# Another order at the start of the matmul stream: the column table on the token queue, the selection table late, fillers and the first turn ahead of the table products

## The chip, the cores and the metric

One Trainium2 chip, all 8 cores. Each core runs the same program on its own input. The metric is the device time in microseconds of the slowest core. No core waits for another one.

## What is computed

A hybrid layer on a residual stream x of 4 x 512 x 128 tokens, in float32: a Mamba-like block, an expert block, attention over 16 heads and the same expert block again, each on the layer-normed stream and added to it. Only the start of the first block matters here:

```python
x = L0_attn_a_hidden
x = x + attn_a(layernorm(x), W_in, conv_w, conv_b, W_dt, b_dt, A_log, D, W_out, g_in, g_out)
x = x + ffn(layernorm(x), ...);  x = x + attn_b(layernorm(x), ...);  x = x + ffn(layernorm(x), ...)

# attn_a
h = rms(hidden, g_in)
proj = h @ W_in.T                      # z | x | B | C | dt_raw
x = silu(causal_conv(proj_x, conv_w, 4 taps) + conv_b)
dt = softplus((dt_raw @ W_dt.T + b_dt).mean over the 32 channels of a head)
# then a chunked scan over the sequence with decays exp(cumsum(-exp(A_log) * dt)), a gate, rms and W_out
```

## The kernel before

Each core owns 64 positions of the four sequences and computes what they need of the earlier ones. Its 2,048 tokens (zeros ahead of the sequence's start) lie in 16 tiles of 128; tiles 0 to 3 are the first group (the first half-tiles and the core's own tokens), loaded and normalized as groups of four. Nothing is planned by a tool: five engines each run a hand-written list in order, and semaphores tie them.

The causal convolution and the input projection are one product: for each of four taps the x part of W_in is scaled by that tap (`wtap`), and a tile of tokens shifted by the tap is multiplied with it. Float32 values are split into a rounded leading part and a remainder (HI, LO), so each product is three matmuls. The step sizes need a small weight matrix `Wc`: W_in's dt rows times `Wm`, which is W_dt averaged over the 32 channels of each head; `bm` is the bias averaged in the same way.

TensorE's list at the start (block.tensor, from L1324), in order:
- two products that spread the row of taps over all partitions (L1329), which wait for the row `taps`;
- a wait for the column table `cols` and the table products of `Wm` (L1335, four records), into the bank `small`;
- seven fillers on the identity (`keep_busy`, L1295, fourteen records), whose results nobody reads;
- `turn(0)` and `turn(1)` (L1183): four transposes each of the normalized tokens of group 0 and 1, into turnA and turnB;
- the product of `Wc` (L1343), for which `Wm` has to be copied, and the table products of `bm` (L1346);
- `first_tile()` (L1303): twelve products of one tile, in the order in which their operands come; then `conv_tile(0, 1)` with the step sizes between its taps (L1188 and L1220), further tiles, the difference products of the decay masks (L1366), and so on.

The other engines' lists that bear on it:
- SyncE's queue issues two token groups, `wx` (the x part of W_in), `rows`, `conv_bias`, two more token groups and the large weights. ScalarE's own queue issues `taps`, `cols`, `win_dt` and `bias`.
- ScalarE copies `Wm` out of PSUM, rounds the convolution bias into `brow`, scales the tokens of group 0 (L534), rounds two taps, copies turn(0) as the halo and own rows (`hP`), rounds turn(1) (`hT`), rounds the other two taps, copies `Wc` and `bm`, then `hown` and the shifted halves.
- VectorE makes statistics of the groups (L757), the tap weights (L816) and the normalized rows of group 1 (L774), then the remainders: of two taps, of half of turn(0), of half of turn(1), of the other taps, and so on; L843 is the remainder of `brow`.
- GpSimd makes constants, among them `sel_r`, a selection table for the expert shares (L397 to L403, first read by the first expert block), then the inverse roots of the variances (`power`, L376), the offsets of group 0 (L410), and later the four decay masks (L441) that the difference products read.

Of the kernel before, what the change touches and what calls it, by code (L numbers as in the profile page):

```python
# [8 lines left out]
ALU = mybir.AluOpType  # L9
ACT = mybir.ActivationFunctionType  # L10
AX_X = mybir.AxisListType.X
F32 = mybir.dt.float32
F32R = mybir.dt.float32r

P = 128
# [16 lines left out]
DI, H, DS, TAPS = 256, 8, 64, 4  # L32
HD, KI, NPAIR, PAD = DI // H, DI // P, H * DS // P, TAPS - 1
E, F = 8, 128
# [49 lines left out]
def hybrid_layer(nc, x_win, cols_d, taps_d, rows_d, bias_d, wx_d, wdt_d, wzbc_d, wo_d, att_d, gu_d, dn_d, db_d, out):  # L84
    with ExitStack() as ctx:
# [15 lines left out]
        pS = bank("small")  # L101
# [3 lines left out]
        cols = sb("cols", [P, NCOL])  # L105
        rows = sb("rows", [P, NROW])
        bias = sb("bias", [1, NBIAS])
        conv_bias = sb("conv_bias", [P, DI])
        wx = sb("wx", [P, DI])
        win_dt = sb("win_dt", [H, DM])  # L110
# [7 lines left out]
        def col(name):  # L118
            return cols[:, COLS[name][0]:COLS[name][1]]
# [5 lines left out]
        ident = sb("ident", [P, P])  # L125
# [6 lines left out]
        headmean = sb("headmean", [P, H // KI])  # L132
        bar = sb("bar", [P, E, E])
        sel_r = sb("sel_r", [P, E, P], F32R)
# [6 lines left out]
        brow = sb("brow", [CH, NBIAS], F32R)  # L141
        Wm = sb("Wm", [H, H])
# [106 lines left out]
        sel_made, zeroed = sems("sel_made zeroed")  # L249
# [90 lines left out]
        @block.sync  # L340
        def _(sp):
            for g in range(2):
                sp.dma_start(x[:, 4 * g:4 * g + 4, :], x_win[:, 4 * g:4 * g + 4, :]).then_inc(x_in[g], 16)
            sp.dma_start(wx[:, :], wx_d).then_inc(wx_in, 16)
            sp.dma_start(rows[:, :], rows_d.partition_broadcast(P)).then_inc(row_in, 16)
            sp.dma_start(conv_bias[:, :], bias_d[0:DI].partition_broadcast(P)).then_inc(row_in, 16)
            for g in range(2, NG):
                sp.dma_start(x[:, 4 * g:4 * g + 4, :], x_win[:, 4 * g:4 * g + 4, :]).then_inc(x_in[g], 16)
            sp.dma_start(wzbc[:, :], wzbc_d).then_inc(wzbc_in, 16)
            sp.dma_start(gu_raw[:, :, :], gu_d).then_inc(gu_in, 16)  # L350
            sp.dma_start(WoT[:, :, :], wo_d).then_inc(wo_in, 16)
            sp.dma_start(wdn[:, :, :], dn_d).then_inc(dn_in, 16)
            for at in (0, E, TWICE, TWICE + E):
                sp.dma_start(db[at:at + E, :], db_d).then_inc(db_in, 16)
            sp.dma_start(attw[:, :], att_d).then_inc(att_in, 16)

            sp.wait_ge(xk_ready, 1)
            sp.dma_start(out[:, 0, :], xk[:, 3, 0, :]).then_inc(out_done, 16)
            sp.wait_ge(out_done, 16 * NOWN)

        @block.gpsimd
        def _(pool):
            steps = [0]

            def link(ins):
                steps[0] += 1
                ins.then_inc(pool_step, 1)
                pool.wait_ge(pool_step, steps[0])
# [25 lines left out]
                ins = pool.memset(half_tiles(tap)[:, :, 0:NB, 0:PAD - tap].bitcast(F32), 0.0)  # L394
            ins.then_inc(heads_zero, 1)
            pool.memset(brow[:, :].bitcast(F32), 0.0).then_inc(heads_zero, 1)
            link(pool.memset(sel_r[:, :, :].bitcast(F32), 0.0))  # L397
            for at in (0, E):
                ins = pool.affine_select(out=sel_r[:, :, :], in_=sel_r[:, :, :].bitcast(F32), compare_op=ALU.not_equal,
                                         fill=1.0, base=-at, pattern=[[-1, E], [0, P]], channel_multiplier=1)  # L400
                if at == 0:
                    link(ins)
            ins.then_inc(sel_made, 1)  # L403
            power(lr[:, 0:4], lv[:, 0:4], 4, (ln_var, ln_rstd), 1)

            def offsets(k, g):
# [53 lines left out]
            pool.memset(wp[:, :, :, :, :].bitcast(F32), 0.0).then_inc(zeroed, 1)  # L460
            pool.memset(wT[:, :].bitcast(F32), 0.0).then_inc(zeroed, 1)
            pool.memset(down_bias[:, :].bitcast(F32), 0.0).then_inc(zeroed, 1)

            pool.wait_ge(xb_ready, 4)
            for g in range(2):
# [43 lines left out]
        @block.scalar  # L509
        def _(act):  # L510
            act.dma_start(taps_row, taps_d.unsqueeze(0)).then_inc(taps_in, 16)
            act.dma_start(cols[:, :], cols_d).then_inc(col_in, 16)
            act.dma_start(win_dt[:, :], wdt_d).then_inc(dt_in, 16)
            act.dma_start(bias[:, :], bias_d.unsqueeze(0)).then_inc(bias_in, 16)

            def copy(dst, src, done, scale=1.0):
                return act.activation(dst, src, ACT.Copy, scale=scale).then_inc(done, 1)  # L517
# [1 line left out]

            act.preload_act_table_set("natural_log_exp_and_others")  # L520

            act.wait_ge(wm_psum, 1)
            copy(Wm[:, :], pS[0:H, 0:H], wm_made)
            act.wait_ge(bias_in, 16)
            act.wait_ge(heads_zero, 2)

            copy(brow[0:1, 0:DI], bias[:, 0:DI], brow_hi)

            def scaled(k, g):

# [7 lines left out]
            def rounded_taps(half):  # L538
                act.wait_ge(wtap_made, 2 - half)
                k = slice(half * TAPS // 2, (half + 1) * TAPS // 2)  # L540
                copy(WxT[:, HI, k, :], wtap[:, k, :], wtap_hi)
# [2 lines left out]
            act.wait_ge(hT_psum, 1)  # L544
            act.wait_ge(col_in, 16)
            copy(hP[:, HI, PAD, :], pT[0][:, :], h0_hi, col("gin"))

            def rounded(g):
                act.wait_ge(hT_psum, g + 1)
# [1 line left out]
                copy(hT[:, HI, :, at:at + P], pT[g % 2][:, :].rearrange("p (b l) -> p b l", b=NB), hT_hi, col("gin"))  # L551

            rounded(1)
            rounded_taps(0)
            act.wait_ge(wc_psum, 1)
            act.activation(Wc[:, HI, :], pS[:, H:2 * H], ACT.Copy)
            copy(bm[:, :], pS[:, 2 * H:3 * H], wc_hi)

            act.wait_ge(h0_lo, 2)
            copy(hown[:, :], pT[0][:, TOK:], hown_ready, col("gin"))  # L560

            for tap in range(PAD):
                n = CH - (PAD - tap)
# [617 lines left out]
        def _(pe):  # L1181
# [14 lines left out]
            def turn(g):  # L1196
                if g in (0, 3):
                    pe.wait_ge(h_scaled, g // 3 + 1)
                else:
                    pe.wait_ge(h_ready, g)  # L1200
                if g == 2:
                    pe.wait_ge(h0_lo, 2)
                    pe.wait_ge(hown_ready, 1)
                if g == 3:
                    pe.wait_ge(hT_ready, 1)
                for i in range(4):
                    ins = turned(pT[g % 2][:, i * P:(i + 1) * P], h[:, 4 * g + i, :])
                ins.then_inc(hT_psum, 1)
# [83 lines left out]
            def keep_busy(n, weights, rows, where=pZ[0]):  # L1292

                for _ in range(n):
                    pe.matmul(where[:, 0:rows.shape[1]], weights, rows, start=True, stop=True)  # L1295
# [31 lines left out]
            for half in (1, 0):  # L1327
                c = slice(half * TAPS * DI // 2, (half + 1) * TAPS * DI // 2)
                pe.matmul(pX[half][:, :], ones_r[0:1, :].bitcast(F32), taps_row[:, c], start=True,  # L1329
                          stop=True).then_inc(taps_psum, 1)  # L1330
            pe.wait_ge(col_in, 16)
            n = H // KI
            wdt = col("wdt").rearrange("p (k r) -> p k r", k=KI)
            for k in range(KI):
                ins = pe.matmul(pS[0:H, k * n:(k + 1) * n], wdt[:, k, :], headmean[:, :], start=True, stop=True)  # L1335
            ins.then_inc(wm_psum, 1)
            pe.wait_ge(ident_made, 1)
            keep_busy(7, ident[:, :], ident[:, :])
            turn(0)
            turn(1)  # L1340
            pe.wait_ge(dt_in, 16)
            pe.wait_ge(wm_made, 1)
            pe.matmul(pS[:, H:2 * H], win_dt[:, :], Wm[:, :], start=True, stop=True)  # L1343
            for k in range(KI):
                at = COLS["bdt"][0] + k
                ins = pe.matmul(pS[:, 2 * H + k * n:2 * H + (k + 1) * n], cols[:, at:at + 1].to_broadcast([P, P]),  # L1346
                                headmean[:, :], start=True, stop=True)
            ins.then_inc(wc_psum, 1)
            first_tile()
            conv_tile(0, 1, group=0)  # L1350
            pe.wait_ge(hT_ready, 1)
# [357 lines left out]
```

## Time and profile before

| | us |
|---|---|
| median of 3 runs | 113.27 (113.14 to 113.95) |
| the profiled execution | 113.05 |
| span of its slowest core (core 1) | 111.3 |
| spans of all cores | 108.8 to 111.3 |
| TensorE busy in that span | 101.7 (91%) |
| VectorE, ScalarE, GpSimd busy | 77.9, 54.8, 34.6 |

All times are from the start of a core's span. A busy TensorE need not run at its peak: how long its products take has to be read beside it. In chains and timelines a row stands for several instructions of one kind (x4), and its length runs from the first one's start.

### The profile page before, as it was taken

To read this page: it belongs to the slowest core of one execution; us is meant where nothing else is said; L and a number is where in the kernel's file an instruction comes from. 1 tells how busy PE (TensorE), PEld (TensorE's weight loads), DVE (VectorE), ACT (ScalarE), POOL (GpSimd) and SP (SyncE) were. 2 spreads that over 40 slices of the span, in tenths; PEclk is the share of its full clock that TensorE was granted. 3 is DMA by queue.
4 is the path that set the end of the run, shared out by engine and by line. 5 is a ranking of instruction groups with operands and counts; after the bars stand their busy time and mean duration, and the time that the engine had idled before them with its cause. 6 is when DMAs were issued, how large, how long until landed. Compare 5 with 4: busy or idle time off the path is not lost.

```text
span 111.3 us, 2296 instructions; the slowest of 8 cores (108.8 to 111.3 us)
## 1 busy us (share of the span) xinstructions
PE 101.7 (91%) x849; PEld 91.0 (82%) x849; DVE 77.9 (70%) x235; ACT 54.8 (49%) x129; POOL 34.6 (31%) x69
## 2 busy tenths in 40 slices
PE   0759999999999999999999899999999969999991
PEld 0409899998998986788979689899989968789990
DVE  0259689979898999993175865699536784567962
ACT  0408369972661997305424434998034001179900
POOL 6983072879900802204200340014140001200320
PEclk9999999999999999999999999999999999999999
DMA  2975998300000000000000000000000000000001
GB/s 49 98 147 151 267 296 312 125 6 3 3 0 6 0 0 0 0 6 0 0 0 6 0 0 0 0 9 0 0 0 0 6 0 0 0 0 0 6 0 47
DMA packets 2255, 4.29 MB, mean 39 GB/s; under 512 B 538, under 2 KB 1218, under 8 KB 2116
## 3 DMA queue, kind: packets, MB, share of 16 engines
q1 hardware_dynamic: 1936, 4.04, 14.0%
q10 hardware_dynamic: 308, 0.11, 0.4%
q8 instruction: 7, 0.11, 0.4%
q14 instruction: 4, 0.03, 0.1%
HBM read 4.01 MB, written 0.13 MB: 37 GB/s over the span
## 4 chain that ended last, share of the span: by engine, by line
PE 69%; DVE 17%; DMA 6%; issue 3%; ACT 1%; ACTq 0%; DVEq 0%
PE stateEven L1295 8%; PE convB L1188 7%; DMA cols<-in_cols 6%; PE convA L1188 6%; PE small L1551 3%; PE stateOdd L1551 3%; DVE xc L887 3%; PE convC L1188 3%; PE convC L1452 2%; PE stateEven L1268 2%; PE small L1220 2%; PE stateOdd L1188 2%; PE convA L1303 2%; PE small L1183 1%; DVE xc L884 1%
## 5 line engine op out<-in xcount | busy, mean ns | idle before, releaser
L376 POOL TENSOR_TENSOR lr<-lv,minus_half 128x1 f32<-128x1 f32 (+1 forms) x10 | 7.5, 755 | 19.7 <-DVE lv L1003 15.6
L1295 PE MATMUL stateEven<-WxT 128*128 128x256 f32 x59 | 9.2, 296 | 0.0
L496 POOL TENSOR_SCALAR xc<-xc 128x512 f32<-128x512 f32 x4 | 3.3, 814 | 18.4 <-ACT xc L694 18.4
L1295 PEld LDWEIGHTS stateEven<-WxT 128*128 128x128 f32 x59 | 7.8, 193 | 0.2
L757 DVE BATCH_NORM_STATS2 bst<-x 128x6 f32<-128x128 f32 x16 | 3.5, 280 | 6.3 <-DMA x<-in_x 6.3
L1188 PE MATMUL convA<-WxT,hT 128*128 128x256 f32 x48 | 7.8, 293 | 0.0
L1188 PEld LDWEIGHTS convA<-WxT,hT 128*128 128x128 f32 x48 | 6.4, 189 | 0.0
L1074 DVE TENSOR_TENSOR xc<-xc,xs 128x512 f32<-128x512 f32 (+1 forms) x10 | 5.7, 583 | 0.3
L1188 PE MATMUL convB<-WxT,hT 128*128 128x256 f32 x36 | 5.5, 295 | 0.0
L1329 PE MATMUL convB<-xs,ones_r 1*128 1x512 f32 x2 | 2.0, 1122 | 3.4 <-DMA xs<-in_taps 3.4
L1551 PE MATMUL small<-wdn,xc 128*128 128x128 f32 x32 | 4.9, 275 | 0.0
L1551 PE MATMUL stateOdd<-wdn,xc 128*128 128x128 f32 x32 | 4.9, 275 | 0.0
L441 POOL TENSOR_TENSOR A<-laR,tri 128x512 fp32r<-128x512 f32 x4 | 4.5, 1161 | 0.8 <-DVE laR L859 0.8
L1188 PEld LDWEIGHTS convB<-WxT,hT 128*128 128x128 f32 x36 | 4.7, 189 | 0.1
L1551 PEld LDWEIGHTS stateOdd<-wdn,xc 128*128 128x128 f32 x32 | 4.2, 192 | 0.0
L1551 PEld LDWEIGHTS small<-wdn,xc 128*128 128x128 f32 x32 | 4.2, 192 | 0.0
L467 POOL TENSOR_TENSOR M<-M,tri 128x512 f32<-128x512 f32 x2 | 2.5, 1288 | 5.4 <-DVE xc L807 5.4
L1188 PE MATMUL convC<-WxT,wgu 128*128 128x256 f32 x24 | 4.0, 299 | 0.0
L376 POOL TENSOR_TENSOR yrs<-yv,minus_half 128x1 f32<-128x1 f32 x2 | 1.1, 562 | 9.3 <-DVE yv L987 9.3
L517 ACT ACTIVATE Zs<-stateEven,cols 128x256 f32<-128x256 f32 x2 | 0.9, 475 | 6.2 <-PE stateOdd L1287 4.5
L930 DVE TENSOR_TENSOR xs<-xc,dec 128x256 f32<-128x256 f32 x2 | 0.8, 425 | 4.4 <-ACT xc L623 4.4
L1268 PE MATMUL stateEven<-xs,h 128*128 128x256 f32 (+1 forms) x12 | 3.7, 404 | 0.0
(347 smaller groups left out, 307.4 us busy)
## 6 DMA issues: line engine op xcount, KB each, us to landing
x<-in_x SPq DMA_DIRECT2D x4, 256.0 KB, 8.3
gu_raw<-in_gu SPq DMA_DIRECT2D x1, 1024.0 KB, 13.6
wzbc<-in_wzbc SPq DMA_DIRECT2D x1, 640.0 KB, 13.7
wdn<-in_dn SPq DMA_DIRECT2D x1, 512.0 KB, 10.0
attw<-in_att SPq DMA_DIRECT2D x1, 256.0 KB, 7.1
wx<-in_wx SPq DMA_DIRECT2D x1, 128.0 KB, 7.1
conv_bias<-in_bias SPq DMA_DIRECT2D x1, 128.0 KB, 9.4
WoT<-in_wo SPq DMA_DIRECT2D x1, 128.0 KB, 11.6
```

The costliest lines, as they stand in the source:

```text
L376: pool.tensor_tensor(dst, src, minus_half[:, 0:n], ALU.pow).then_inc(done[1], 1)
L441: pool.tensor_tensor(A2[:, a, g, :, :, :], parity(laR[:, a, :].bitcast(F32), g).unsqueeze(3).to_broadcast([P, NOWN, NPAIR, CH]), tri[:, :] ...
L467: pool.tensor_tensor(M[:, g, :, :], M[:, g, :, :], tri[:, :].unsqueeze(1).to_broadcast([P, NOWN * NPAIR, CH]), ALU.mult).then_inc(M_ready, 1)
L496: pool.tensor_scalar(up[:, e, :], up[:, e, :], GLU_LIMIT + 1.0, 1.0 - GLU_LIMIT, ALU.min, ALU.max).then_inc(clip_ready, 1)
L757: ins = dve.bn_stats(bst[:, i, :], x[:, i, :])
L887: ins = dve.scalar_tensor_tensor(fir_rows(u), fir_bank(u)[:, 1 + tap:1 + tap + SPAN], tap_col(k, tap), fir_rows(u), ALU.mult, ALU.add)
L1074: dve.tensor_tensor(av[:, e, c], up[:, e, c], gl[:, e, c], ALU.mult).then_inc(av_ready, 1)
L1188: ins = pe.matmul(dst, left(a), right(b), start=start and n == 0, stop=stop and n == 2, skip_group_check=shared_bank)
L1220: ins = pe.matmul(pS[:, P + 2 * H * i:P + 2 * H * (i + 1)], tokens(a, i, PAD), Wc[:, :, :].rearrange("p a h -> p (a h)"), start=a == HI, s ...
L1268: ins = pe.matmul(sum_bank(b), h[at:at + k, i, :], xs[at:at + k, i, :], start=n == 0, stop=i >= NT - NB, skip_group_check=True)
L1295: pe.matmul(where[:, 0:rows.shape[1]], weights, rows, start=True, stop=True)
L1551: ins = pe.matmul([pZ[1], pS][t][:, 0:DM], av[:, e, t * P:(t + 1) * P], wdn[:, e, :], start=False, stop=e == E - 1)
```

## The change

The column table `cols` leaves ScalarE's queue and is issued third on SyncE's, behind the first two token groups. GpSimd builds `sel_r` after the zeroed tiles of the middle of the kernel instead of ahead of the inverse roots. On TensorE the fillers and turn(0) move ahead of the wait for `cols`; all eight table products (`Wm` and `bm`) follow turn(0), under one semaphore, and turn(1) follows them; the product of `Wc` stays behind turn(1). On ScalarE the copy of `Wm` moves behind the copy of turn(0), the second half of the taps is rounded ahead of turn(1) instead of behind it, and the rounding of the bias row moves behind `hown`.

```diff
@@ -341,6 +341,7 @@
         def _(sp):
             for g in range(2):
                 sp.dma_start(x[:, 4 * g:4 * g + 4, :], x_win[:, 4 * g:4 * g + 4, :]).then_inc(x_in[g], 16)
+            sp.dma_start(cols[:, :], cols_d).then_inc(col_in, 16)
             sp.dma_start(wx[:, :], wx_d).then_inc(wx_in, 16)
             sp.dma_start(rows[:, :], rows_d.partition_broadcast(P)).then_inc(row_in, 16)
             sp.dma_start(conv_bias[:, :], bias_d[0:DI].partition_broadcast(P)).then_inc(row_in, 16)
@@ -394,13 +395,6 @@
                 ins = pool.memset(half_tiles(tap)[:, :, 0:NB, 0:PAD - tap].bitcast(F32), 0.0)
             ins.then_inc(heads_zero, 1)
             pool.memset(brow[:, :].bitcast(F32), 0.0).then_inc(heads_zero, 1)
-            link(pool.memset(sel_r[:, :, :].bitcast(F32), 0.0))
-            for at in (0, E):
-                ins = pool.affine_select(out=sel_r[:, :, :], in_=sel_r[:, :, :].bitcast(F32), compare_op=ALU.not_equal,
-                                         fill=1.0, base=-at, pattern=[[-1, E], [0, P]], channel_multiplier=1)
-                if at == 0:
-                    link(ins)
-            ins.then_inc(sel_made, 1)
             power(lr[:, 0:4], lv[:, 0:4], 4, (ln_var, ln_rstd), 1)
 
             def offsets(k, g):
@@ -460,6 +454,13 @@
             pool.memset(wp[:, :, :, :, :].bitcast(F32), 0.0).then_inc(zeroed, 1)
             pool.memset(wT[:, :].bitcast(F32), 0.0).then_inc(zeroed, 1)
             pool.memset(down_bias[:, :].bitcast(F32), 0.0).then_inc(zeroed, 1)
+            link(pool.memset(sel_r[:, :, :].bitcast(F32), 0.0))
+            for at in (0, E):
+                ins = pool.affine_select(out=sel_r[:, :, :], in_=sel_r[:, :, :].bitcast(F32), compare_op=ALU.not_equal,
+                                         fill=1.0, base=-at, pattern=[[-1, E], [0, P]], channel_multiplier=1)
+                if at == 0:
+                    link(ins)
+            ins.then_inc(sel_made, 1)
 
             pool.wait_ge(xb_ready, 4)
             for g in range(2):
@@ -509,7 +510,6 @@
         @block.scalar
         def _(act):
             act.dma_start(taps_row, taps_d.unsqueeze(0)).then_inc(taps_in, 16)
-            act.dma_start(cols[:, :], cols_d).then_inc(col_in, 16)
             act.dma_start(win_dt[:, :], wdt_d).then_inc(dt_in, 16)
             act.dma_start(bias[:, :], bias_d.unsqueeze(0)).then_inc(bias_in, 16)
 
@@ -519,12 +519,6 @@
 
             act.preload_act_table_set("natural_log_exp_and_others")
 
-            act.wait_ge(wm_psum, 1)
-            copy(Wm[:, :], pS[0:H, 0:H], wm_made)
-            act.wait_ge(bias_in, 16)
-            act.wait_ge(heads_zero, 2)
-
-            copy(brow[0:1, 0:DI], bias[:, 0:DI], brow_hi)
 
             def scaled(k, g):
 
@@ -544,6 +538,9 @@
             act.wait_ge(hT_psum, 1)
             act.wait_ge(col_in, 16)
             copy(hP[:, HI, PAD, :], pT[0][:, :], h0_hi, col("gin"))
+            act.wait_ge(wm_psum, 1)
+            copy(Wm[:, :], pS[0:H, 0:H], wm_made)
+            rounded_taps(0)
 
             def rounded(g):
                 act.wait_ge(hT_psum, g + 1)
@@ -551,13 +548,16 @@
                 copy(hT[:, HI, :, at:at + P], pT[g % 2][:, :].rearrange("p (b l) -> p b l", b=NB), hT_hi, col("gin"))
 
             rounded(1)
-            rounded_taps(0)
             act.wait_ge(wc_psum, 1)
             act.activation(Wc[:, HI, :], pS[:, H:2 * H], ACT.Copy)
             copy(bm[:, :], pS[:, 2 * H:3 * H], wc_hi)
 
             act.wait_ge(h0_lo, 2)
             copy(hown[:, :], pT[0][:, TOK:], hown_ready, col("gin"))
+            act.wait_ge(bias_in, 16)
+            act.wait_ge(heads_zero, 2)
+
+            copy(brow[0:1, 0:DI], bias[:, 0:DI], brow_hi)
 
             for tap in range(PAD):
                 n = CH - (PAD - tap)
@@ -1328,24 +1328,23 @@
                 c = slice(half * TAPS * DI // 2, (half + 1) * TAPS * DI // 2)
                 pe.matmul(pX[half][:, :], ones_r[0:1, :].bitcast(F32), taps_row[:, c], start=True,
                           stop=True).then_inc(taps_psum, 1)
+            pe.wait_ge(ident_made, 1)
+            keep_busy(7, ident[:, :], ident[:, :])
+            turn(0)
             pe.wait_ge(col_in, 16)
             n = H // KI
             wdt = col("wdt").rearrange("p (k r) -> p k r", k=KI)
             for k in range(KI):
-                ins = pe.matmul(pS[0:H, k * n:(k + 1) * n], wdt[:, k, :], headmean[:, :], start=True, stop=True)
-            ins.then_inc(wm_psum, 1)
-            pe.wait_ge(ident_made, 1)
-            keep_busy(7, ident[:, :], ident[:, :])
-            turn(0)
-            turn(1)
-            pe.wait_ge(dt_in, 16)
-            pe.wait_ge(wm_made, 1)
-            pe.matmul(pS[:, H:2 * H], win_dt[:, :], Wm[:, :], start=True, stop=True)
+                pe.matmul(pS[0:H, k * n:(k + 1) * n], wdt[:, k, :], headmean[:, :], start=True, stop=True)
             for k in range(KI):
                 at = COLS["bdt"][0] + k
                 ins = pe.matmul(pS[:, 2 * H + k * n:2 * H + (k + 1) * n], cols[:, at:at + 1].to_broadcast([P, P]),
                                 headmean[:, :], start=True, stop=True)
-            ins.then_inc(wc_psum, 1)
+            ins.then_inc(wm_psum, 1)
+            turn(1)
+            pe.wait_ge(dt_in, 16)
+            pe.wait_ge(wm_made, 1)
+            pe.matmul(pS[:, H:2 * H], win_dt[:, :], Wm[:, :], start=True, stop=True).then_inc(wc_psum, 1)
             first_tile()
             conv_tile(0, 1, group=0)
             pe.wait_ge(hT_ready, 1)
```

## Rows read from the trace of the kernel before

**Rows 1.** Spans and granted clock of the cores (three of eight).
```profile
core 0: 108.8 us, clock 1.000
core 1: 111.3 us, clock 1.000
...
core 7: 110.9 us, clock 1.000
```

**Rows 2.** Chain that ended last, core 1, 0 to 17 us: start, us, what.
```profile
1.32 7.18 DMA cols<-in_cols
...
8.55 0.25 PE small L1335 x4
8.80 3.29 PE stateEven L1295 x14
12.09 0.85 PE turnA L1183 x4
12.94 0.85 PE turnB L1183 x4
...
14.31 0.55 PE small L1346 x4
14.87 1.69 PE convA L1303 x12
16.55 0.36 PE convA L1188 x3
```

**Rows 3.** The same chain of core 7.
```profile
6.99 3.29 PE stateEven L1295 x14
...
11.13 0.85 PE turnB L1183 x4
...
12.50 0.94 PE small L1346 x4
13.45 2.77 PE convA L1303 x12
16.21 0.51 PE convA L1188 x3
```

**Rows 4.** The same chain of core 0.
```profile
6.95 3.25 PE stateEven L1295 x14
10.20 0.54 PE turnA L1183 x4
...
14.15 0.35 PE convA L1188 x3
```

**Rows 5.** The same chain of core 3, its first turn.
```profile
10.18 0.89 PE turnA L1183 x4
```

**Rows 6.** Timeline of core 1, 6 to 12 us: start, us, engine, line, operation.
```profile
5.19 1.91 PE L1329 MATMUL convA<-xs,ones_r 1*128 1x512 f32 x2
5.77 1.09 POOL L399 TENSOR_SCALAR_AFFINE_SELECT sel_r<-sel_r 128x1024 fp32r<-128x1024 f32 x1
...
6.97 1.03 POOL L376 TENSOR_TENSOR lr<-lv,minus_half 128x4 f32<-128x4 f32 x1
8.15 0.20 POOL L410 TENSOR_TENSOR nm<-nmu,lr 128x4 f32<-128x4 f32 x1
...
8.91 0.41 ACT L517 ACTIVATE brow<-bias 1x256 fp32r<-1x256 f32 x1
9.23 1.63 ACT L534 ACTIVATE h<-x,nm,lr 128x128 f32<-128x128 f32 x4
...
10.95 1.11 DVE L774 TENSOR_SCALAR h<-x,mv,lr 128x128 f32<-128x128 f32 x4
```

**Rows 7.** Timeline of core 1, 12 to 18 us: the rounding of turn(1).
```profile
13.83 0.69 ACT L517 ACTIVATE hT<-turnB,cols 128x512 fp32r<-128x512 f32 x1 [0.17 <-PE turnB L1183]
```

**Rows 8.** Busy time in a stretch, core 1: us, PE, PEld, DVE, ACT, POOL, clock, DMA.
```profile
18.00:22.00 4.00, 4.00 (x36) 3.96 (x35) 3.82 (x24) 3.88 (x13) 2.81 (x4) 1.00 0.47 183
```

**Rows 9.** Timeline of core 1, 24 to 32 us, GpSimd: the masks.
```profile
23.10 4.52 POOL L441 TENSOR_TENSOR A<-laR,tri 128x512 fp32r<-128x512 f32 x4 [0.85 <-DVE laR L859]
```

**Rows 10.** Timeline of core 1, 24 to 32 us, TensorE: the second difference product.
```profile
27.77 0.70 PE L1366 MATMUL turnB<-A,after_half_r 128*128 128x512 f32 x2
```

## The prediction

> **What bounds the kernel now.** I read the spans of the cores first, then each core's chain of work that ended last over its first 17 us, and last the timelines of the engines. The slowest core, core 1, sets the time: 111.3 us of span, 113.05 us for the profiled execution, so 1.75 us lie around the span [rows 1]. The reader is to see that the cores differ only in their start. The first product of the first whole convolution tile (L1188) begins at 16.55 us on core 1, 14.15 on core 0 and 16.21 on core 7 [rows 2 to 4]; from there to the end they need 94.75, 94.65 and 94.69 us. So the change is worth what it does to that one moment on the slowest core, plus what it makes late behind it.
>
> On core 1 the chain up to there is a transfer and then TensorE. The column table lands at 8.50 us, four small table products take 0.25, fourteen filler passes 3.29, turn(0) and turn(1) 0.85 each, then the other table products and the first tile (L1303) [rows 2]. The tap rows were spread by 7.10 (5.19 + 1.91) [rows 6], so TensorE stood idle for 1.4 us.
>
> The second thing to see is TensorE's pace. The granted clock reads 1.000 for the whole of every core [rows 1], so the pace has to be read from durations. Four turns take 0.85 us on core 1 and 0.54 on core 0; the twelve products of the first tile take 2.77 us on core 7, while core 0 does three such products in 0.35, or 1.40 for twelve [rows 2 to 4]. The ratio is about two, that of the levels 1.2 and 2.4 GHz. When does it rise? On core 0 by the end of the fillers: its first turn is fast already. On core 1 only after both turns: they take 0.85 each, and the four products at 14.31 are the first fast ones (0.55, against 0.94 on core 7). On core 7 fillers, both turns and the table products passed without a rise, and the whole first tile ran at the lower pace. A slow first turn is found on five of the eight cores, namely 1, 3, 4, 6 and 7; one more of them stands in [rows 5].
>
> **The change, part by part** (core 1's times).
>
> Fillers ahead of the column wait: they start at 7.10 instead of 8.80 and end at 10.39. That is 1.70 us earlier, the whole possible gain.
>
> Turn(0) needs the scaled tokens. Today ScalarE begins them at 9.23, behind the weight-table copy and the bias row (8.91); its offsets were ready at 8.35 (8.15 + 0.20) [rows 6]. With the two copies gone it begins at 8.4 and ends, 1.63 later, at 10.03. GpSimd's power today starts at 6.97, right behind the selection table (5.77 + 1.09 = 6.86) [rows 6]; moving the table away gives between 0 and 0.5 us, I take 0, since 10.03 is already covered by the fillers. If that cover were gone (scaling unchanged, 10.86), turn(0) would lose 0.5 us. So turn(0) runs 10.39 to 11.24 at the lower pace.
>
> The table products now all stand between the turns: 0.25 for the first four, and for the four of the bias table 0.55 to 0.94 by pace [rows 2, 3]. They end at 12.04 to 12.43. Turn(1) needs VectorE's normalized rows, ready at 12.06 (10.95 + 1.11) [rows 6], and nothing in the change makes the tokens land sooner. So it ends between 12.95 and 13.28, against 13.79: of 1.70 us, 0.5 to 0.85 are left.
>
> ScalarE's order there (halo copy, weight table, taps) is done by about 12.8, so rounding the taps first costs nothing: the late thing is turn(1). Its rounding takes 0.69 and ended at 14.52 (13.83 + 0.69) [rows 7]; it will end at 13.7 to 14.0. From there to L1188 it was 2.03 us (16.55 - 14.52), VectorE's subtractions and the end of the first tile, unchanged in kind. At the upper pace L1188 starts at 15.7 to 16.05.
>
> The bias row (0.41 on ScalarE [rows 6]) moves behind the own-rows copy, and VectorE's subtraction queued behind it waits for it. From there both engines are full (3.82 and 3.88 of 4.00 us in 18 to 22 us [rows 8]), so what GpSimd waits for comes later by about as much: its four masks end at 27.62 (23.10 + 4.52) [rows 9], and TensorE's second difference product starts at 27.77 [rows 10], with no room. This takes back between 0 and 0.41; I take 0.3, as the masks stand nearest. If TensorE itself is late, it costs nothing.
>
> The column table, 27.5 KB, queues behind the tokens. It lands at 8.50 today and is needed at 11.24: 2.7 us of room. The selection table is built after 30 us on GpSimd and is first needed by the experts, far later. Both at zero.
>
> At the upper pace the sum is 113.05 - (0.5 to 0.85) + 0.3 = 112.5 to 112.85.
>
> **The pace** is where I differ from that sum. Today fillers and both turns stand back to back, 4.99 us on core 1 (8.80 to 13.79), and five cores needed more than the fillers and turn(0). The change cuts this run after turn(0), 4.14 us in, by eight products of four columns each. Core 7 shows that such products do not bring the rise, and that after a miss the next chance is the first tile: there it rose about 3.0 us in. A miss costs this: first tile from 13.75 to 14.05, plus 2.77, ends at 16.5 to 16.85 instead of 15.7 to 16.05; behind it each microsecond at the lower pace loses half of one. From below nothing more (rise as on core 7); from above as long again as core 7 needed, 3.0 us, so 1.5 lost. L1188's effective start is then 16.5 to 18.35 against 16.55 today: 0 to 1.8 us worse. The slowest of several cores that miss counts, so I take the upper part, +1.4, and no give-back, as TensorE is late itself: 113.05 + 1.4 = 114.45, rounded 114.5.
>
> The Trainium skill ("TensorE: Matmul & The Clock Gate", Part 4: PE-mode transpose) says that transposes do not count as busy for the clock in the way matmuls do. By it the gap that matters would be fillers' end to first tile, 12.09 to 14.87 now and 10.39 to about 13.75 after, longer on every core, and the sum would be the missed one, 114.5 or more. Whether the trace agrees is open: core 7's two turns brought no rise, core 1's did come before one.
>
> **The rivals.**
>
> A, the other side: the rise still comes in time on every core, since the run begins 1.7 us earlier. For it: cores 0, 2 and 5 needed little more than the fillers. Against: the five others. It decides from the point where no core enters L1303 slow. Time 112.5 to 112.85, or 112.0 if the give-back is hidden and turn(1) follows at the upper pace.
>
> B, the change does not do what it says: the start only trades an idle wait for products in front of turn(1). It ends at 13.28 or, with tokens landing a little later, 13.5, and the bias row takes 0.4: 113.0 to 113.2.
>
> C, the column table lands late: behind 512 KB of tokens it would have to slip by over 2.7 us to matter, and each further microsecond delays turn(1) by as much. Against it: VectorE normalizes the second token group from 10.95 on, so the queue's tokens are down before the 11.24 at which the table is needed. 115 or more.
>
> **How the numbers follow.** About 1% is what a measurement of this kernel can tell from no change; against the median of 113.27 the bounds are 112.14 and 114.40. The profiled 113.05 lies 0.22 below that median, well inside its runs (113.14 to 113.95).
> If each of the five exposed cores misses with 1 in 4, none does with 0.75 to the fifth, 0.24. So the forecast, a miss on some core, gets 0.57 of the rest (some misses will fall on cores with slack), of it 0.46 above 114.40 and 0.11 below; its own range is 113.6 to 115.4. A gets 0.26, of it 0.09 under 112.14; B 0.13, all within 1%; C 0.04, all slower. Faster 0.09, same 0.11 + 0.17 + 0.13 = 0.41, slower 0.50. The range leaves out about 0.1 on each side, A's fast end and C with the longest misses: 112.3 to 115.4.
>
> **What would show it.** Right: fillers start within 0.1 us of the last tap product on all cores, turn(0) by 10.5; the slowest core runs L1303 in about 2.8 us and its L1188 products start slow. The end stays about 94.7 us behind L1188 where that is fast, and further where it is slow. Wrong: L1303 takes about 1.7 to 1.9 us on every core and the spans fall together to 110.5 to 111 (A); a wait for the column table ahead of the table products (C); turn(1) waiting for VectorE's rows at the upper pace would say that the products are no bound at all. The bias step is right if the second difference product starts later behind L1188 than the 11.2 us of core 1 (27.77 - 16.55).

## The result, and the profile after

| | before | after |
|---|---|---|
| median, timed side by side (5 executions each) | 113.36 us (113.14 to 116.37) | 115.62 us (114.85 to 115.78) |
| ratio after to before, 95% interval | | 1.0166 (1.0124 to 1.0208) |
| profiled execution | 113.05 | 115.78 |
| span of its slowest core | 111.3 (core 1) | 114.1 (core 2) |
| fastest core of that execution | 108.8 | 109.4 |

The kernel became slower by 1.2 to 2.1%. Applied to the 113.27 us of the front, the ratio gives 115.15. The ratios here and below leave out executions in which a die ran at a lower clock or that stand over 1.5% above the fastest of their kernel; one core whose clock rises late can put an execution there, so where that matters the medians over all executions are told too.

The spans of the cores after, beside [rows 1]:

```profile
core 1: 113.2 us, clock 1.000
core 2: 114.1 us, clock 1.000
...
core 4: 113.3 us, clock 1.000
core 5: 112.0 us, clock 1.000
...
core 7: 109.4 us, clock 1.000
```

Before, all cores lay within 2.5 us; now four of them stand apart at 112.0 to 114.1, and again the clock column says 1.000 for each. The chain that ended last on core 2 answers to [rows 2 to 4] (start, us, what):

```profile
6.70 3.29 PE stateEven L1295 x14
9.99 0.85 PE turnA L1183 x4
...
11.02 0.95 PE small L1341 x4
11.97 0.95 PE turnB L1183 x4
...
13.74 2.90 PE convA L1303 x12
16.65 0.64 PE convA L1188 x3
```

The fillers start right behind the tap products, as the change meant. But the first tile takes 2.90 us, the slow 2.77 of core 7 before [rows 3] and not the 1.69 of core 1 [rows 2]. TensorE's timeline of core 2 shows how long the lower pace lasts (start, us, engine, line, operation):

```profile
19.50 0.99 PE L1188 MATMUL convA<-WxT,hT 128*128 128x256 f32 x3
...
23.66 0.60 PE L1188 MATMUL convB<-WxT,hT 128*128 128x256 f32 x3
```

The same three products take 0.99 us until after 20 us and 0.60 from 23.66 on. From L1188's start in the timeline to the end core 2 needs 97.66 us, the undisturbed cores of the same execution 95.5 and core 1 of before 94.91. So 2.1 to 2.75 us of the slowest core's 2.8 us (114.1 against 111.3) are the pace. The upper figure is the likelier one: in start_held below, which has neither of the two small losses told further on, the three cores with as late a rise need 97.58 to 97.75.

Cores 1 and 4 are late for another reason. Core 1's chain:

```profile
0.79 6.03 DMA x<-in_x
...
6.85 0.88 DVE bst L757 x4
...
9.84 0.69 ACT h L528 x2
...
11.54 1.11 PE turnA L1183 x4
...
15.56 2.90 PE convA L1303 x12
18.46 0.43 PE convA L1188 x2
```

Its first tokens landed at 6.82, so turn(0) could not start before 11.54, and the fillers had ended 1.2 us earlier; then it missed the rise too.

Cores 0, 3, 6 and 7 run the first tile in 1.82 us. Two small losses show there, where the pace hides nothing. Every core of before needs 94.8 to 95.0 us from L1188's start in the timeline to the end, these four 95.5. The first loss, core 7 after, timeline of several engines:

```profile
13.93 0.53 PE L1188 MATMUL convA<-WxT,hT 128*128 128x256 f32 x3
...
14.09 0.40 ACT L517 ACTIVATE brow<-bias 1x256 fp32r<-1x256 f32 x1
...
14.53 0.42 DVE L843 TENSOR_TENSOR brow<-bias,brow 1x256 fp32r<-1x256 f32 x1 [0.38 <-ACT brow L517]
...
18.39 0.36 PE L1220 MATMUL small<-Wc,hT 128*128 128x16 f32 x2 [0.21 <-DVE dt L792]
...
25.60 0.71 PE L1365 MATMUL turnB<-A,after_half_r 128*128 128x512 f32 x2
```

VectorE waits 0.38 us for the bias row behind `hown`, and TensorE then 0.21 for VectorE at 18.39. The second difference product starts 11.67 us behind L1188 (25.60 - 13.93). In before's timeline of core 1 it was 11.38 (27.77 [rows 10] less the start of this row):

```profile
16.39 0.52 PE L1188 MATMUL convA<-WxT,hT 128*128 128x256 f32 x3
```

The second loss, the last VectorE step ahead of the decays, core 3 after and then core 3 before:

```profile
30.19 2.33 POOL L459 TENSOR_SCALAR_AFFINE_SELECT sel_r<-sel_r 128x1024 fp32r<-128x1024 f32 x2
32.12 0.51 DVE L798 SCALAR_TENSOR_TENSOR dt<-dt 128x96 f32<-128x96 f32 x1
```

```profile
31.70 0.25 DVE L798 SCALAR_TENSOR_TENSOR dt<-dt 128x96 f32<-128x96 f32 x1
```

L798 began at 32.12 and ended at 32.63, GpSimd's table at 32.52: VectorE's 0.25 us became 0.51 because the table was being built.

### The profile page after: what moved, and what is told of

It is laid out like the page before. It is cut to its first block, busy times and chain, and to the rows that moved or that the text cites. A ratio compares the mean times of both kernels' runs of the same rounds, so it can differ in the third digit from the quotient of the medians.

```text
span 114.1 us, 2296 instructions; the slowest of 8 cores (109.4 to 114.1 us)
## 1 busy us (share of the span) xinstructions
PE 106.0 (93%) x849; PEld 95.4 (84%) x849; DVE 77.2 (68%) x235; ACT 54.8 (48%) x129; POOL 33.8 (30%) x69
## 4 chain that ended last, share of the span: by engine, by line
PE 75%; DVE 17%; issue 3%; DMA 2%; ACT 1%; DVEq 0%; ACTq 0%
PE convB L1188 8%; PE stateEven L1295 8%; PE convA L1188 7%; PE small L1550 3%; PE stateOdd L1550 3%; DVE xc L887 3%; PE convC L1188 3%; PE convA L1303 3%; PE small L1220 2%; PE convC L1451 2%; PE stateEven L1268 2%; PE convB L1329 2%; DMA xs<-in_taps 2%; PE stateOdd L1188 2%; PE convA L1329 1%
## 5 line engine op out<-in xcount | busy, mean ns | idle before, releaser
L1188 PE MATMUL convA<-WxT,hT 128*128 128x256 f32 x48 | 9.3, 331 | 0.0
L1188 PEld LDWEIGHTS convA<-WxT,hT 128*128 128x128 f32 x48 | 7.7, 225 | 0.0
L1188 PE MATMUL convB<-WxT,hT 128*128 128x256 f32 x36 | 6.6, 337 | 0.0
L1188 PEld LDWEIGHTS convB<-WxT,hT 128*128 128x128 f32 x36 | 5.8, 235 | 0.1
L528 ACT ACTIVATE h<-x,nm,lr 128x128 f32<-128x128 f32 x8 | 3.3, 481 | 4.5 <-POOL nm L404 4.5
L1295 PEld LDWEIGHTS stateEven<-ident 128*128 128x128 f32 x14 | 3.1, 330 | 1.5 <-issue 1.5
L1188 PE MATMUL convC<-WxT,wgu 128*128 128x256 f32 x24 | 4.0, 299 | 0.0
```

The costliest lines, as they stand in the source:

```text
L528: ins = act.activation(h[:, t, :], x[:, t, :], ACT.Identity, bias=nm[:, k, i:i + 1], scale=lr[:, t:t + 1])
L1188: ins = pe.matmul(dst, left(a), right(b), start=start and n == 0, stop=stop and n == 2, skip_group_check=shared_bank)
```

## The experiments

The theory to be tested was that of the prediction: table products between the turns cut TensorE's run, cores miss the clock's rise, and the bias row costs 0.3. The rivals: the late bias row and table alone, the column table on the token queue, or the early fillers themselves. A useful count beside the time is how many core spans reach 112.0 us over the executions, called slow spans here: 9 of 96 for the kernel before beside the first two experiments, 16 of 40 for the kernel after. The count is coarse, since a core that merely starts late reaches 112.0 as well (core 4 of before_cut below: 112.3 us, its fillers at 8.80, its first tile at the upper pace); so the first tile's duration in the profile stands beside it. Ratios are to runs of the kernel before on the same chip.

**turns_joined: the kernel after with no products between the turns.**

```diff
             keep_busy(7, ident[:, :], ident[:, :])
-            turn(0)
             pe.wait_ge(col_in, 16)
...
             ins.then_inc(wm_psum, 1)
+            turn(0)
             turn(1)
...
+            pe.matmul(pS[:, H:2 * H], win_dt[:, :], Wm[:, :], start=True, stop=True)
+            for k in range(KI):
+                at = COLS["bdt"][0] + k
...
             first_tile()
```

> The changed kernel with its two turns back to back again: the four products of Wm stand ahead of turn(0), the four of the bias table behind the Wc product as before the change; all else as changed. Pace theory: the run of fillers and turns is 5.2 us long again, the first tile at half pace (2.8 us or more) becomes as rare as in the kernel before, and the slowest span falls from 113 to 114 to about 111.5 to 112: 113.0 to 113.8 us. Rival, the late bias row and selection table: they are untouched, so 115 to 115.7 us as the changed kernel, with the slow cores as many as there. Rival, the tokens' queue: untouched as well, 115 us.

Measured: 112.33 and 112.65 us in two executions, 114.23 to 114.67 in the other four; ratio 0.9898 (0.9817 to 0.9978), which rests on the two. Over all executions the medians are 114.32 and, before, 113.65. So the expected 113.0 to 113.8 was not met: two executions are below it and four above. Slow core spans: 10 of 48. In each of the four, two to four core spans are over 112. TensorE's timeline of cores 4 and 6 of one execution shows what parts them:

```profile
9.71 0.66 PE L1183 MATMUL turnA<-ident,h 128*128 128x128 f32 x4
10.21 0.60 PE L1183 MATMUL turnB<-ident,h 128*128 128x128 f32 x4
12.33 1.81 PE L1303 MATMUL convA<-WxT,hT 128*128 128x256 f32 x12 [0.15 <-issue]
```

```profile
11.52 1.11 PE L1183 MATMUL turnB<-ident,h 128*128 128x128 f32 x4 [0.49 <-DVE h L774]
13.96 2.91 PE L1303 MATMUL convA<-WxT,hT 128*128 128x256 f32 x12
```

Joining the turns gives a part back, but slow spans are not as rare as in the kernel before. Core 6 waits for its second tokens inside what was to be one run, and misses; core 7, which misses too, waited 0.57 us ahead of its first turn. So the products between the turns are not all that can cost a core the rise; that these waits did it here is argued, not shown.

**before_cut: the kernel before with the bias table's four products between the turns, and nothing else.**

```diff
             turn(0)
+            for k in range(KI):
+                at = COLS["bdt"][0] + k
+                pe.matmul(pS[:, 2 * H + k * n:2 * H + (k + 1) * n], cols[:, at:at + 1].to_broadcast([P, P]),
+                          headmean[:, :], start=True, stop=True)
             turn(1)
...
```

> The kernel before with one thing changed: the four bias-table products stand between turn(0) and turn(1) instead of behind the Wc product. Pace theory: the run of fillers and turns is cut after 4.2 us, so some core of eight nearly always runs the first tile at half pace: 114.3 to 115.5 us. Rivals (late bias row, late selection table, column table on the tokens' queue): none of these is in this kernel, and 0.55 to 0.94 us of products only change places with turn(1), so 113.2 to 113.9 us.

Measured: 115.65 us, just above the expected 114.3 to 115.5; ratio 1.0127 (1.0041 to 1.0213). Slow core spans are 17 of 48 against 9 of 96, and those of 113.0 us or more 6 of 48 against 2 of 96. In its profile the first tile takes 2.90 us on two of eight cores, in the kernel before's on one. Core 1, TensorE's timeline:

```profile
12.32 1.09 PE L1183 MATMUL turnB<-ident,h 128*128 128x128 f32 x4
14.24 2.90 PE L1303 MATMUL convA<-WxT,hT 128*128 128x256 f32 x12 [0.30 <-issue]
```

The cut alone, with every other line as before, brings the missed rise more often. This is the prediction's pace step by itself, and the late bias row, the late selection table and the moved column table have no part in it.

**bias_back and sel_early: the two give-backs, each undone alone in the kernel after.**

```diff
             rounded_taps(1)
+            act.wait_ge(bias_in, 16)
+            act.wait_ge(heads_zero, 2)
+
+            copy(brow[0:1, 0:DI], bias[:, 0:DI], brow_hi)
...
```

> The changed kernel with the rounding of the bias row back early, between the first taps and the halo copy. On cores whose first tile runs at the full pace, the distance from the first L1188 product to the end was 95.5 us in the changed kernel against 94.9 before. If the bias row gives back 0.3 us, as predicted, it falls to 95.2; if it costs nothing, it stays at 95.5. The slowest core is one with a slow first tile, so the time itself stays at 114.5 to 115.8 by the pace theory and by every other that holds the bias row harmless for it; by the rival that late items make the loss it falls below 114.5.

```diff
             pool.memset(brow[:, :].bitcast(F32), 0.0).then_inc(heads_zero, 1)
+            link(pool.memset(sel_r[:, :, :].bitcast(F32), 0.0))
...
+            ins.then_inc(sel_made, 1)
             power(lr[:, 0:4], lv[:, 0:4], 4, (ln_var, ln_rstd), 1)
...
```

> The changed kernel with the selection table built at its old place, ahead of GpSimd's first power. On cores with a fast first tile the distance from the first L1188 product to the end falls from 95.5 to about 95.25 if VectorE's L798 (0.51 us beside the late table, 0.25 before) is what took the rest; it stays at 95.5 if that was chance. The time stays at 114.5 to 115.8 by the pace theory; by the rival that the late items make the loss it falls below 114.5.

Measured once each: 113.8 and 114.65 us, with three and five cores whose first tile took 2.90. The 113.8 lies below the expected 114.5 to 115.8, where the rival of the late items had put it; it is a single execution, and start_only below, with both items early and still a loss, decides against that rival. Not all of these first tiles are a missed rise: on three of sel_early's five cores and one of bias_back's three the turns had taken 0.63 to 0.66 us, so the clock had risen and fell again (see the last section). The figure to read is the distance from L1188 to the end on cores with a fast first tile: 95.53 in the kernel after, 95.19 to 95.24 with the bias row back, 95.26 to 95.28 with the table back. So the bias row costs 0.3 and the table 0.25, and together they are the 0.6 by which after's warm cores are behind before's. Core 3 with the table early:

```profile
32.13 0.25 DVE L798 SCALAR_TENSOR_TENSOR dt<-dt 128x96 f32<-128x96 f32 x1
```

**start_only: turns joined, bias row and selection table early; of the change the early fillers and the token queue are left.** The edits are those of the three kernels above, and on ScalarE the second half of the taps goes back behind `rounded(1)`.

> Of the change only the start is kept: fillers run right behind the tap products, the Wm products follow them, then both turns back to back, then the Wc and the bias-table products; the column table stays on the tokens' queue. ScalarE's late items and the selection table are back at their early places, and the second half of the taps is rounded behind turn(1). Pace theory with the two give-backs: the distance from the first L1188 product to the end is 94.9 us again, the fillers start at 6.5 to 7.1, L1188 of a core with late tokens at about 15.5 to 16.0, and a slow first tile is as rare as in the kernel before: 112.2 to 113.2 us, ratio 0.985 to 0.998. Rival, that the tokens alone set the start: nothing is gained, 113.0 to 113.6 us.

Measured: 114.59 us, ratio 1.0123 (1.0041 to 1.0205); over all executions the kernel before has a median of 113.72 beside it. The expectation failed: slow core spans 14 of 48, against 12 of 128 of before. The give-backs are gone (94.90 to 94.95 from L1188 to the end on cores 2, 3 and 5), so the loss is pace alone. Core 0:

```profile
6.45 3.36 PE L1295 MATMUL stateEven<-ident 128*128 128x128 f32 x14
9.96 1.11 PE L1183 MATMUL turnA<-ident,h 128*128 128x128 f32 x4
11.76 1.12 PE L1183 MATMUL turnB<-ident,h 128*128 128x128 f32 x4 [0.68 <-DVE h L774]
14.20 2.91 PE L1303 MATMUL convA<-WxT,hT 128*128 128x256 f32 x12
```

The fillers are over at 9.8 us. Turn(1) has to wait for tokens, which nothing in the change brings sooner, and the first tile comes 1.3 us after it.

**start_bridge: start_only with two fillers ahead of the first tile and the bias table's products inside it** (in another PSUM bank, with a copy of their own on ScalarE), to close the second gap.

```diff
+            keep_busy(2, ident[:, :], ident[:, :])
             first_tile()
...
```

> start_only with the run carried on up to the first tile: two fillers behind the Wc product, and the four bias-table products inside the first tile, ahead of its last wait, in a bank of their own. Pace theory: fewer slow first tiles than in start_only, and on cores at half pace the first tile no longer waits for the four products (0.94 us there); 111.8 to 112.8 us. Rival, that a slow first tile comes by chance whatever runs ahead of it: the same spread as start_only.

Measured: 114.86 us, ratio 1.0109 (1.006 to 1.0159); slow core spans 22 of 104. The expected 111.8 to 112.8 failed as well: fillers and products in the last gap don't mend the loss.

**cols_back: the kernel after with the column table on ScalarE's queue again.**

```diff
-            sp.dma_start(cols[:, :], cols_d).then_inc(col_in, 16)
...
+            act.dma_start(cols[:, :], cols_d).then_inc(col_in, 16)
```

> The changed kernel with the column table back on ScalarE's queue. If the token queue matters, the two token groups land earlier or later than 4.1 to 6.9 and 6.0 to 8.0 us, or the table products wait; if not, they land in the same spread, no core waits for the table, and the time is 114.5 to 115.8 as the changed kernel.

Measured once: 115.92 us, the first tile at 2.90 on seven of eight cores. The loss is there with the table on its old queue, so the new queue is not what it needs.

The theory was now wider: the fillers are the part of the start whose length is free, and started early they end before the tokens are there. Then more of them, not fewer, should make the kernel faster.

**start_long and after_long: three fillers more in start_only, and in the kernel after.**

```diff
-            keep_busy(7, ident[:, :], ident[:, :])
+            keep_busy(10, ident[:, :], ident[:, :])
```

> start_only with 10 fillers in place of 7. Theory (what the start loses is the unbroken run of TensorE: with 7 fillers from 6.45 us it stops at 9.8 us, ahead of tokens that are ready between 9.9 and 12.2 us): three more fillers of 0.47 us carry it to about 11.2 us, so that at most two of the eight cores still run their first tile in 2.90 us and the kernel takes 112.6 to 113.6 us, no longer than the kernel before (113.7). Rival (the fillers' length plays no part, the missed rise comes by chance): as many cores miss as in start_only (4 of 8), and the three fillers' 1.4 us delay the turn of cores whose tokens are ready at 9.9 us: 114.6 to 115.8 us.

> The kernel after with 10 fillers in place of 7, nothing else. Theory: the fillers now end at about 11.2 us, when most cores' first tokens are ready; the products between the turns still cut the run, the selection table and the bias row still cost 0.25 and 0.3 us: 114.0 to 114.9 us, faster than the kernel after (115.6) although TensorE has 1.4 us more to do. Rival (the fillers' length plays no part): turn(0) comes up to 1.4 us later on six of eight cores and the time is 115.6 to 117.0 us.

Measured: start_long 112.22 us (112.16 to 112.76), ratio 0.9884 (0.9833 to 0.9934), no slow core span in 48; faster than its expected 112.6 to 113.6, and each execution below the fastest one of the kernel before beside it (112.8; over all executions 114.12). After_long 112.99 to 113.87 us in eight executions and 116.48 in one, ratio 0.9971 (0.9931 to 1.0011), 2 slow spans of 72 where the kernel after has 16 of 40. Adding 1.3 us of work (4.64 against 3.36 us of fillers) to the engine that bounds the kernel took some 2 us off. Core 2 of start_long and core 4 of after_long, which rise late and still in time:

```profile
6.44 4.64 PE L1295 MATMUL stateEven<-ident 128*128 128x128 f32 x20
11.19 1.11 PE L1183 MATMUL turnA<-ident,h 128*128 128x128 f32 x4
12.09 0.85 PE L1183 MATMUL turnB<-ident,h 128*128 128x128 f32 x4
13.77 1.95 PE L1303 MATMUL convA<-WxT,hT 128*128 128x256 f32 x12
```

```profile
6.61 4.63 PE L1295 MATMUL stateEven<-ident 128*128 128x128 f32 x20
11.03 1.06 PE L1183 MATMUL turnA<-ident,h 128*128 128x128 f32 x4
12.69 0.63 PE L1183 MATMUL turnB<-ident,h 128*128 128x128 f32 x4
14.23 1.89 PE L1303 MATMUL convA<-WxT,hT 128*128 128x256 f32 x12 [0.59 <-issue]
```

After_long came out below its expectation (114.0 to 114.9): even the cut between the turns is nearly harmless behind the longer fillers.

**joined_long: turns_joined with 10 fillers.**

> turns_joined (both turns back to back, the products around them) with 10 fillers in place of 7. Theory: nearly all cores have the clock's rise by the first tile; what is left of the loss is the selection table and the bias row, 0.55 us, against an earlier start: 112.6 to 113.6 us, and below turns_joined (114.3). Rival (the fillers' length plays no part): 114.3 to 115.7 us.

Measured: 113.16 to 113.93 us in the six executions that the ratio keeps, in the middle 113.57; ratio 1.0008 (0.9961 to 1.0055), 1 slow span of 48. The middle is at the upper end of the expected range. It is steadier than turns_joined, but slower than that kernel's two good executions (112.33, 112.65): where the rise comes in time anyway, the added fillers cost close to a microsecond.

**start_held: start_only with the column wait ahead of the fillers again.**

```diff
+            pe.wait_ge(col_in, 16)
             keep_busy(7, ident[:, :], ident[:, :])
...
-            pe.wait_ge(col_in, 16)
```

> start_only with one line moved: TensorE waits for the column table ahead of the fillers again, so that they start when the table lands and not behind the tap products. Theory: the fillers start later (7 to 9 us) and end as the tokens are ready, one or two of eight cores miss the rise: 113.0 to 113.9 us, below start_only (114.6) although the start is held back. Rival (the order on ScalarE or the products' new places are what start_only pays for, not the early fillers): 114.6 us or more, since the wait can only delay.

Measured: 112.65 to 112.79 us in three executions, 115.62 to 117.27 in seven; ratio 0.9934 (0.9871 to 0.9996), which rests on the three. Not as expected. Where every core has the rise it is fast, but in most executions a core misses, and for longer: 13 slow spans of 80, all over 113. In the profile three of eight cores miss. Core 7:

```profile
8.08 3.33 PE L1295 MATMUL stateEven<-ident 128*128 128x128 f32 x14 [1.57 <-DMA cols<-in_cols]
11.52 1.11 PE L1183 MATMUL turnA<-ident,h 128*128 128x128 f32 x4
...
14.81 2.91 PE L1303 MATMUL convA<-WxT,hT 128*128 128x256 f32 x12
```

These fillers end where the turns begin, and the rise is missed all the same. So holding seven fillers back until they meet the turns is no remedy by itself; of the two, place and number, it is the number that the runs show to help.

**before_long: the kernel before with 10 fillers.**

> The kernel before with 10 fillers in place of 7 and nothing of the change. It parts the two gains of start_long, an unbroken run and an earlier start. Theory (the column wait still holds the fillers to 7 to 8.8 us, so that three more of them end up to 1.4 us behind ready tokens): no core misses the rise, but the first tile starts later on the cores whose table lands late: 113.0 to 114.2 us, 0.8 us or more above start_long (112.2). Rival (only the fillers' number matters, where they start doesn't): 112.0 to 112.8 us, as start_long.

Measured: 113.84 us, ratio 1.001 (0.998 to 1.0039), as expected. In its profile no core runs a slow first tile, but the column wait costs now what the rise gains; its 10 slow spans of 96 are late starts, none above 112.6. Core 4:

```profile
9.01 4.55 PE L1295 MATMUL stateEven<-ident 128*128 128x128 f32 x20
13.40 0.60 PE L1183 MATMUL turnA<-ident,h 128*128 128x128 f32 x4
```

The turn waits for fillers that a late table had held. The gain of start_long needs both, the early start and the longer run; it is the one version here that is ahead of the kernel before in every execution, by 1.2% (0.7 to 1.7).

## Why the prediction was right, and where it was not

The forecast was 114.5 us, slower by a missed rise on some core; 115.62 was measured, 0.2 above the range, and 115.15 by the ratio. The mechanism was the right one; two of its terms were too small and its reason was half of the story.

- Fillers at the tap products' end: right, 6.43 to 7.39 us in the timelines of all eight cores.
- "Turn(0) by 10.5": right on six cores, wrong on cores 1 and 4 (11.54 and 11.64). The step took core 1's token times of before as fixed. Over the profiles of all kernels, first tokens land anywhere from 3.6 to 7.0 us, and the 7.0 is from before_cut, which has the old queues; so this is chance and not the change.
- The missed rise on the slowest core, with a first tile of about 2.8 us: right (2.90), and before_cut shows the named cut as a sufficient cause. The explanation was incomplete: "the change cuts this run by eight products" is not the whole of it. In start_only nothing stands between the turns and slow spans are still frequent (14 of 48). There the fillers start 1.2 us earlier than before (6.65 against 7.80 us, the mean of eight cores) and end earlier while the tokens come when they came; that this is the reason is argued. After_long keeps the cut and loses nearly all misses. What the runs show is that three more fillers nearly end the slow spans of all three early starts: from 16 of 40 to 2 of 72 (after), from 14 of 48 to none of 48 (start_only), from 10 of 48 to 1 of 48 (turns_joined).
- The size of a miss was too small. "From above as long again as core 7 needed", 1.5 us lost behind L1188: L1188 began as reckoned (16.65, forecast 16.5 to 16.85), but core 2 stayed slow until after 20 us and lost 2.1 to 2.75. The sum's +1.4 was 2.3 in the medians (115.62 - 113.36). The chance was low too: 1 in 4 for each of five cores was assumed, four of eight cores missed in the profile.
- The bias row's give-back of 0.3: right, 0.3 by bias_back, on the path that was named (brow, VectorE, the difference products). "No give-back, as TensorE is late itself" agrees with cores 1 and 4, which need 94.94 us behind L1188.
- The selection table "at zero": wrong, 0.25 us. Its consumer is indeed far away; what it delays is a VectorE instruction that has nothing to do with it. With it the sign "the end stays about 94.7 us behind L1188" failed on the fast cores: 0.6 us more than before, where the forecast had 0.3 for the bias row alone.
- The column table at zero: right, no product waited for it in the profile, and cols_back changed nothing for the better.
- The Trainium skill ("TensorE: Matmul & The Clock Gate", Part 4: PE-mode transpose) was cited for transposes not counting as the other matmuls do. By it the forecast was the same missed rise, so the result does not part the two readings; and although its gap was to grow on every core, half of the cores missed and half did not. The runs lean its way in one point: joining the transposes to the fillers still left 10 slow spans of 48, three more fillers none of 48 or 2 of 72. No run replaced the transposes by other products, so it stays open.

Not settled is what decides a single core's rise. An unbroken run by itself is not it: on core 2 after TensorE was busy without a gap from 2.96 to 13.44 us, with tap products, fillers, both turns and the table products, and its first tile still ran at the lower pace. Nor is it settled why start_held misses more often than the kernel before (13 slow spans of 80 against 24 of 240, which may still be chance), as its fillers wait for the same table. The remaining difference between the two is the table's queue, the place of the `Wm` products and ScalarE's order; they were not tried apart.

## What to carry to other kernels

Work that only keeps TensorE busy is not waste to be moved forward freely: when it starts earlier, ask what now stands between its end and the first real products, and try a longer run of it. Here three fillers more paid for themselves, and seven held back until the products were ready did not. Such a loss is not read from the mean clock or from one core but from the duration of one known group of products on every core, over several executions. And work that is moved to a "free" engine at a later time should be priced against the other engine's instructions that run beside it, not only against its consumer.

## What was not expected of the hardware

**A VectorE instruction held until GpSimd's ends.** L798 took 0.25 us alone and 0.51 beside the building of the table, in the rows above. The Trainium skill ("SBUF — State Buffer", section "Who interferes with whom") says that a VectorE instruction with two inputs in SBUF contends with a GpSimd instruction that reads SBUF. L798 has two such inputs and the table's selects read SBUF, so the trace agrees, with 0.26 us. In the kernel before the same table stood early and held another: its variances (L763) on core 4 took 1.06 us, to 6.90, where the table ended at 6.87; the same step takes 0.17 on core 7 after. This instruction has one input only, so it is not the two-input case.

**A granted clock that fell again.** On core 0 of bias_back, busy time by stretch (us, PE, PEld, DVE, ACT, POOL, clock, DMA share, GB/s):

```profile
8.00:10.00 2.00, 2.00 (x11) 1.94 (x10) 1.93 (x10) 1.94 (x5) 0.91 (x2) 1.00 1.01 235
10.20:13.30 3.10, 2.53 (x22) 2.02 (x20) 2.62 (x9) 2.61 (x8) 0.87 (x5) 1.00 0.99 304
13.60:16.70 3.10, 3.10 (x17) 3.10 (x16) 2.97 (x15) 2.41 (x6) 1.12 (x3) 0.50 0.99 366
17.00:20.00 3.00, 3.00 (x27) 3.00 (x28) 2.73 (x17) 2.91 (x10) 2.48 (x4) 1.00 0.29 108
```

From 10.2 to 13.3 us TensorE was busy for 2.53 of 3.10 us at 2.4 GHz, with the turns, the products between them and the waits for tokens in it; from 13.6 to 16.7 it was granted 1.2 GHz, while busy throughout, and then 2.4 again. So a rise that came early enough was lost once more. The change brought such falls too: the mean granted clock of a core is below 0.99 in 10 of 40 core executions of the kernel after and 5 of 48 each of turns_joined and start_only, but in 1 of 608 of the kernel before, none of 48 of before_cut and none of 80 of start_held; with ten fillers it is 3 of 264. They cost less than a missed rise, as one of the ten reached 112.0 us, and no term of the prediction had them. The first row also shows that the column reads 1.00 ahead of any rise: such a mean can show a fall, but not the slow beginning.
